# A small vision transformer block on one core: the feed-forward product in the second pass, and the order of mask and product matmuls in the shifted scores

**Trace summary.** The page is one execution under the profiler, slowest core; times in us unless marked ns, Lnnn a source line. Parts: engine busy times, 40 slices in busy tenths (PEclk is TensorE's granted clock), DMA queues, the critical chain, the costliest instruction groups (busy, mean ns, idle before and its releaser), DMA issues.

```text
span 325.3 us, 7971 instructions
## 1 busy us (share of the span) xinstructions
PE 288.0 (89%) x3050; PEld 232.8 (72%) x3050; DVE 246.2 (76%) x573; ACT 171.2 (53%) x287; POOL 216.1 (66%) x276
## 2 busy tenths in 40 slices
PE   6799999999999999999999999999999999435552
PEld 3767688788779878888887887798788767223331
DVE  2447577878778788787787787787877856689995
ACT  4347764763773575566647637735744552053320
POOL 4435867877977976886788679678664863144651
PEclk9589999999999999999999999999999999855555
DMA  7703030020030020110200200200000000001224
GB/s 231 236 21 86 0 87 4 2 84 2 2 87 2 19 67 3 49 39 2 86 0 2 86 3 2 85 2 2 4 0 2 2 0 2 0 3 56 57 63 123
DMA packets 7888, 13.03 MB, mean 40 GB/s; under 512 B 1310, under 2 KB 4139, under 8 KB 7851
## 3 DMA queue, kind: packets, MB, share of 16 engines
q1 hardware_dynamic: 7850, 12.53, 13.0%
HBM read 10.10 MB, written 2.42 MB: 39 GB/s over the span
## 4 chain that ended last, share of the span: by engine, by line
PE 69%; issue 8%; ACT 7%; POOL 7%; DVE 3%; DMA 3%; SPq 1%; POOLq 0%; ACTq 0%
PE bank L364 12%; PE scores L477 10%; PE bank L412 10%; PE scores L470 6%; PE bank L440 5%; PE bank L491 5%; PE scores L507 5%; PE bank L401 5%; POOL y_fp L903 4%; PE scores L512 4%; DMA x_sb<-x_groups 3%; PE bank L522 2%; ACT ln_high L648 2%; POOL h L909 1%; PE bank L381 1%
## 5 line engine op out<-in xcount | busy, mean ns | idle before, releaser
L864 POOL TENSOR_TENSOR probs_low<-probs,probs_high 111x888 f16<-111x888 f32 (+1 forms) x44 | 79.6, 1828 | 12.4 <-ACT probs_high L694 12.4
L994 DVE TENSOR_REDUCE row_max<-scores 111x8 f32<-111x888 f32 (+1 forms) x44 | 46.1, 1049 | 12.6 <-PE scores L512 12.4
L694 ACT ACTIVATE probs<-scores 111x888 f32<-111x888 f32 (+1 forms) x44 | 39.6, 900 | 10.9 <-PE scores L477 10.9
L825 POOL TENSOR_TENSOR var_eps<-mean_var,eps_col 111x1 f32<-111x1 f32 (+1 forms) x44 | 8.7, 197 | 51.6 <-DVE mean_var L1008 27.5
L694 ACT ACTIVATE probs_high<-scores 111x888 f16<-111x888 f32 (+1 forms) x44 | 39.8, 905 | 0.0
L364 PE MATMUL bank<-w_tok_high,x_high 128*111 128x256 f32 (+1 forms) x120 | 35.3, 294 | 0.5 <-DVE h L951 0.5
L364 PE MATMUL bank<-w_tok_low,x_high 128*111 128x256 f32 (+1 forms) x120 | 33.7, 281 | 0.0
L364 PE MATMUL bank<-w_tok_high,x_low 128*111 128x256 f32 (+1 forms) x120 | 33.7, 281 | 0.0
L842 POOL TENSOR_TENSOR x_low<-x_sb,x_high 128x666 fp32r<-128x666 f32 (+1 forms) x20 | 31.4, 1572 | 2.8 <-ACT x_high L629 2.8
L1027 DVE TENSOR_REDUCE weighted<-bank 111x68 f32<-111x204 f32 (+1 forms) x88 | 27.5, 362 | 5.8 <-PE bank L401 5.8
L629 ACT ACTIVATE x_high<-x_sb 128x666 fp32r<-128x666 f32 (+1 forms) x22 | 16.1, 737 | 24.1 <-PE bank L364 18.0
(11 more groups left out here) (142 smaller groups left out, 817.5 us busy)
## 6 DMA issues: line engine op xcount, KB each, us to landing
x_sb<-x_groups SPq DMA_DIRECT2D x22, 333.0 KB, 3.0
out<-h SPq DMA_DIRECT2D x10, 192.0 KB
w_tok_sb<-w_tok SPq DMA_DIRECT2D x2, 384.0 KB, 4.5
out<-h SPq DMA_DIRECT2D x10, 30.0 KB
w_k_sb<-w_k SPq DMA_DIRECT2D x1, 256.0 KB, 8.2
w_q_sb<-w_q SPq DMA_DIRECT2D x1, 256.0 KB, 8.2
w_v_sb<-w_v SPq DMA_DIRECT2D x1, 256.0 KB, 8.5
w_ffn_sb<-w_ffn SPq DMA_DIRECT2D x1, 256.0 KB, 7.3
```

Source lines behind the costliest of these rows:

```text
L694: ins = act.activation(dst[:, :, 0:n].rearrange("p (j s) t -> p j s t", j=2), scores[b][0:n, :, 0:4 * ROWS].rearrange("p j (s t) -> p j s ...
L864: pool.tensor_tensor(slots_of(probs_low, b, n), probs[0:n, part, 0:n], slots_of(probs_high, b, n), ALU.subtract).then_inc(probs_low_ready, 1)
L994: dve.tensor_reduce(row_max[0:n, b * 8:(b + 1) * 8].rearrange("p (j s) -> p j s", j=2), scores[b][0:n, :, 0:4 * ROWS].rearrange("p j (s t) ...
```

**Old kernel.**

| | before |
|---|---|
| median of 3 runs (lowest to highest) | 327.29 us (325.12 to 328.11) |
| profiled execution: time, span | 327.12 us, 325.3 us |
| TensorE (PE) busy, share of the span | 288.0 us, 89% |
| VectorE (DVE) | 246.2 us, 76% |
| ScalarE (ACT) | 171.2 us, 53% |
| GpSimd (POOL) | 216.1 us, 66% |
| granted TensorE clock, mean | 0.917 |

**Task.**

```python
h = patches @ W_tok.T + b + pos                     # and the class token ahead
x = layernorm(h)
q, k, v = x @ Wq.T, x @ Wk.T, x @ Wv.T              # 16 heads of 16, each times 256 ** -0.5
s = where(causal, q @ k.T * 16 ** -0.5, -inf)
h = h + (softmax(s) @ v) @ Wproj.T * 256 ** -0.5
y = layernorm(h)
scale = min(448 / max|y|, 448)                      # over all tokens; the weight likewise
y8, w8 = fp8(y * scale), fp8(W_ffn * w_scale)       # rounded to float8_e4m3
ffn = bf16((y8 @ w8.T) / (scale * w_scale) + bias)
out = h + ffn
```

**Modification.** In the shifted scores the mask and maximum matmuls of both halves (`b` = 0 and 1, eight each) are issued before the products of either half. In the second pass GpSimd has no part any more. ScalarE scales each pair twice, once by a further 2 to the 20th, and VectorE takes the magic number's bits from that copy with one AND and OR; the lower bound is applied in the two operations that use the number, and the rounding gives the negated value, for which the factor of the unscaling is negated too. The ffn product is made turned (the weight is the stationary side, output features on the partitions), ScalarE adds the bias as a column for each partition and writes bf16, TensorE turns the result of the neighbouring, previous pair back while the present one is copied, and VectorE adds it to `h` out of PSUM for every pair. The bias is loaded as two columns of 128 instead of as rows.

```diff
+MAGIC_SHIFT = 2.0 ** 20
+SMALLEST = 1.5 * 2.0 ** 14
...
-            sp.dma_start(ffn_bias_sb[:, :], ffn_bias).then_inc(late_weights_loaded, 16)
+            sp.dma_start(bias_cols[:, :], ffn_bias[0:1, :].rearrange("o (c p) -> p (o c)", p=128), allow_slow_non_contiguous=True).then_inc(late_weights_loaded, 16)
...
@@ -470,6 +465,7 @@
                         pe.matmul(scores[b][:, s // 4, (s % 4) * ROWS:(s % 4 + 1) * ROWS],
                                   aux_keys_wide[:, at:at + WIDE], aux_bf[:, :],
                                   start=(s % 4 == 0), stop=False, skip_group_check=True)
+                for b in range(2):
                     for half in range(HALVES):
                         for k, (ks, qs) in enumerate(products):
...
@@ -589,7 +585,7 @@
                 pe.matmul(bank[0][:, 0:rows], amax_col[0:rows, n:n + 1].to_broadcast([rows, 128]),
                           ident_sb[0:rows, 0:rows], start=True, stop=True).then_inc(amax_spread, 1)

-            def ffn_pair(u, p):
+            def turn_rounded(u, p):
                 pe.wait_ge(y_rounded, u + 1)
                 turned = bank[p][:, :].bitcast(BF16)
                 for k in range(2):
@@ -598,13 +594,35 @@
                         mm = pe.transpose(turned[:, s:s + ROWS], y_fp8[p][:, k, c * 128:(c + 1) * 128],
                                           ident_bf[0:ROWS, 0:ROWS])
                 mm.then_inc(y_turned, 1)
+
+            def ffn_products(u, p):
+
                 pe.wait_ge(y_t_copied, u + 1)
                 wait(pe, ffn_ready, u - 1)
+                y_t = y_fp8_t[p][:, :, :].rearrange("p (k c) t -> p c k t", k=2)
+                for half in range(HALVES):
+                    for c in range(HALVES):
+                        mm = pe.matmul(scores[p][:, 0, half * 2 * ROWS:(half + 1) * 2 * ROWS],
+                                       w_fp8[:, c, half * 128:(half + 1) * 128], y_t[:, c, :, 0:ROWS],
+                                       start=(c == 0), stop=(c == HALVES - 1))
+                mm.then_inc(ffn_done, 1)
+
+            def turn_ffn(u, p):
+
+                pe.wait_ge(ffn_ready, u + 1)
+                wait(pe, residual_added, u - 1)
+                back = scores[p][:, 1, :].bitcast(BF16)
                 for k in range(2):
                     for c in range(HALVES):
-                        mm = pe.matmul(scores[p][0:ROWS, 0, k * DIM:(k + 1) * DIM], y_fp8_t[p][:, 2 * k + c, 0:ROWS],
-                                       w_fp8[:, c, :], start=(c == 0), stop=(c == HALVES - 1))
-                mm.then_inc(ffn_done, 1)
+                        s = (2 * k + c) * 128
+                        mm = pe.transpose(back[0:ROWS, s:s + 128], ffn_t[p][:, c, k, :], ident_bf[:, :])
+                mm.then_inc(ffn_turned, 1)
+
+            def ffn_pair(u, p):
+                turn_rounded(u, p)
+                if u > 0:
+                    turn_ffn(u - 1, 1 - p)
+                ffn_products(u, p)

             def await_qk_weights():
...
             pass_two(ffn_pair)
+            turn_ffn(PAIRS - 1, (PAIRS - 1) % 2)
...
@@ -743,13 +761,25 @@

             def scale_pair(u, p):
                 wait(act, y_summed, u - 1)
+                act.activation(y_shifted[p][:, :], normed[:, 2 * u:2 * u + 2, :].rearrange("p g d -> p (g d)"), ACT.Copy,
+                               scale=shift_scale[0:ROWS, :])
                 act.activation(y_scaled[p][:, :], normed[:, 2 * u:2 * u + 2, :].rearrange("p g d -> p (g d)"), ACT.Copy,
                                scale=fp8_scale[0:ROWS, 1:2]).then_inc(y_scaled_done, 1)

-            def copy_turned_and_scale(u, p):
+            def add_bias(u, p):
+
+                act.wait_ge(ffn_done, u + 1)
+                wait(act, ffn_turned, u - 1)
+                for c in range(HALVES):
+                    ins = act.activation(ffn_t[p][:, c, :, :], scores[p][:, 0, c * 2 * ROWS:(c + 1) * 2 * ROWS].rearrange("p (k t) -> p k t", k=2),
+                                         ACT.Identity, bias=bias_cols[:, c:c + 1], scale=unscale[:, 0:1])
+                ins.then_inc(ffn_ready, 1)
+
+            def ffn_step(u, p):
                 copy_turned(u, p)
                 if u + 3 < PAIRS:
                     scale_pair(u + 3, 1 - p)
+                add_bias(u, p)
...
-            act.wait_ge(scale_step, 7)
+            act.wait_ge(shift_scale_ready, 1)
             for u in range(3):
                 scale_pair(u, u % 2)
-            pass_two(copy_turned_and_scale)
+            act.wait_ge(x_scale_ready, 1)
+            pass_two(ffn_step)
...
-            def round_pair(u, p):
-
-                pool.wait_ge(y_summed, u + 1)
-                wait(pool, y_turned, u - 1)
-                pool.tensor_tensor(y_fp8[p][:, :, :].rearrange("p g d -> p (g d)"), y_sum[p][:, :], y_magic[p][:, :],
-                                   ALU.subtract).then_inc(y_rounded, 1)
-
-            def add_residual(u, p):
-                pool.wait_ge(ffn_ready, u + 1)
-                hu = h[:, 2 * u:2 * u + 2, :]
-                pool.tensor_tensor(hu, ffn[p][:, :, :], hu, ALU.add).then_inc(pool_sums, 1)
-
-            def round_and_add(u, p):
-                round_pair(u, p)
-                if u - 3 in POOL_SUMS:
-                    add_residual(u - 3, 1 - p)
-
-            pool.wait_ge(h2_added, GROUPS)
-            pass_two(round_and_add)
...
@@ -1194,30 +1205,26 @@

             def exponents(u, p):
                 dve.wait_ge(y_scaled_done, u + 1)
-                wait(dve, y_rounded, u - 1)
-
-                upper = y_scaled[p][:, :].bitcast(I16).rearrange("p (d two) -> p d two", two=2)[:, :, 1:2]
+                upper = y_shifted[p][:, :].bitcast(I16).rearrange("p (d two) -> p d two", two=2)[:, :, 1:2]
                 dve.tensor_scalar(y_magic[p][:, :].bitcast(I16).rearrange("p (d o) -> p d o", o=1), upper,
-                                  0x7F80, None, ALU.bitwise_and).then_inc(y_exponent, 1)
-
-            def magic_numbers(u, p):
+                                  0x7F80, 0x0040, ALU.bitwise_and, ALU.bitwise_or).then_inc(y_exponent, 1)
+
+            def add_magic(u, p):
                 dve.wait_ge(y_exponent, u + 1)
-                fp8_magic(y_magic[p][:, :], y_magic_done)
-
-            def add_magic(u, p):
-
-
-                dve.wait_ge(y_magic_done, u + 1)
-                dve.scalar_tensor_tensor(out=y_sum[p][:, :], in0=y_scaled[p][:, :], scalar=-FP8_MAX,
-                                         in1=y_magic[p][:, :], op0=ALU.max, op1=ALU.add).then_inc(y_summed, 1)
-
-            def add_bias(u, p):
-                dve.wait_ge(ffn_done, u + 1)
-                wait_sums(dve, u - 2)
-                dve.scalar_tensor_tensor(out=ffn[p][:, :, :], in0=scores[p][0:ROWS, 0, :].rearrange("p (g d) -> p g d", g=2),
-                                         scalar=unscale[0:ROWS, 0:1],
-                                         in1=ffn_bias_sb[:, :].rearrange("p (o d) -> p o d", o=1).to_broadcast([ROWS, 2, DIM]),
-                                         op0=ALU.mult, op1=ALU.add).then_inc(ffn_ready, 1)
+                dve.scalar_tensor_tensor(out=y_sum[p][:, :], in0=y_magic[p][:, :], scalar=SMALLEST, in1=y_scaled[p][:, :],
+                                         op0=ALU.max, op1=ALU.add).then_inc(y_summed, 1)
+
+            def round_pair(u, p):
+                dve.wait_ge(y_summed, u + 1)
+                wait(dve, y_turned, u - 1)
+                dve.scalar_tensor_tensor(out=y_fp8[p][:, :, :].rearrange("p g d -> p (g d)"), in0=y_magic[p][:, :], scalar=SMALLEST,
+                                         in1=y_sum[p][:, :], op0=ALU.max, op1=ALU.subtract).then_inc(y_rounded, 1)
+
+            def add_residual(u, p):
+                dve.wait_ge(ffn_turned, u + 1)
+                hu = h[:, 2 * u:2 * u + 2, :]
+                back = scores[p][:, 1, :].bitcast(BF16)[0:ROWS, 0:2 * DIM].rearrange("p (g d) -> p g d", g=2)
+                dve.tensor_tensor(hu, back, hu, ALU.add).then_inc(residual_added, 1)

             inside = {0: scale_weights, 2: weight_exponents, 4: weight_magic, 6: weight_sums, 8: round_weights}
             pass_one(dve, step, {-4: low_tok_weights, -2: largest_weight})
@@ -1226,36 +1233,27 @@
             dve.tensor_reduce(amax_col[0:ROWS, 1:2], group_amax[:, :], AX_X, ALU.max).then_inc(col_ready, 1)
             spread_amax(1, ROWS)
             make_scale(1)
+            dve.tensor_scalar(shift_scale[:, :], fp8_scale[:, 1:2], MAGIC_SHIFT, None, ALU.mult).then_inc(shift_scale_ready, 1)
             invert_scale(1)
             exponents(0, 0)
-            magic_numbers(0, 0)
             add_magic(0, 0)
+            round_pair(0, 0)
             dve.wait_ge(scale_step, 8)
-            dve.tensor_tensor(unscale[:, :], fp8_unscale[:, 1:2], fp8_unscale[:, 0:1], ALU.mult).then_inc(x_scale_ready, 1)
-
-            def add_residual(u, p):
-                dve.wait_ge(ffn_ready, u + 1)
-                hu = h[:, 2 * u:2 * u + 2, :]
```

(43 more changed lines are left out.)

**Outcome.** Run time went up by 5.5%.

| | before | after |
|---|---|---|
| median (lowest to highest) | 326.94 us (325.12 to 328.11), 4 runs | 344.56 us (342.74 to 347.42), 4 runs |
| ratio, 95% interval | | 1.0548 (1.0496 to 1.0599) |
| profiled execution: time, span | 327.12 us, 325.3 us | 345.83 us, 343.9 us |
| TensorE busy | 288.0 us | 297.7 us |
| granted TensorE clock, mean | 0.917 | 0.872 |

The kernel is 5.5% slower; 325.7 us had been predicted. Ratios leave out executions over 1.5% above the fastest of the same kernel: one of the four of the last experiment, and two of the four of the one before it, whose executions are all listed.

What follows compares the result with a forecast made beforehand. It took the second pass as paced by a VectorE and GpSimd loop, then VectorE, and the first as nearly limited by TensorE. 327.3 - 3.3 (second pass) + 1.7 (first pass) = 325.7 us, range 321.5 to 329.0.

Steps and rivals of the forecast that it cites:

- The exponentials come 0.4 us later, and this reaches the chain in one step of two: First pass: eight more mask matmuls delay the first half's products 0.4 us; hidden in the other step by ScalarE's queries.
- Each group gains 0.15 us of TensorE by one change less between masks and products: First pass: each group loses one change between mask and product matmuls, saving TensorE some 0.15 us.
- the forecast was 2.5 us, taken down to 1.7 us: First pass: net +0.25 us per two groups, by ten, about 2.5 us lost, "perhaps less, say 1.7".
- masks that cost nothing: First pass: case in which the new mask order may cost nothing, giving 322 to 323 us in all.
- its worst case: First pass: 0.4 us reaches the chain in all 22 groups, 8.8 us lost, 332.8 us; slower by over 1% 0.09.
- The second pass gives back 3.3 us: Second pass: without GpSimd, 5.6 us saved over ten intervals, less end costs and some stalls, leaves 3.3 us less.
- 2.65 forecast: Second pass: a pair takes 2.5 us of VectorE plus a short wait for the turned-back product, 2.65 us.
- the 5.6 us that were put down before stalls were taken off: Second pass: ten intervals at 2.65 us a pair instead of 3.21 us give back 5.6 us.

Runs made afterwards that it cites:

- the last experiment: Kernel before with an unread ScalarE copy of 768 columns ahead of each group's exponentials, order of matmuls untouched; 357.40 us, ratio 1.0930.
- the one before it: Kernel before with an unread ScalarE copy of 512 columns ahead of each group's exponentials, order of matmuls untouched; median 342.88 us.

**Why the prediction was wrong.**

**The main cause.** 325.7 us had been predicted; 344.6 us were measured, against 326.9 us before. Nearly all of the first pass is made of 21 steps, each from the shifted scores of one group to those of the next, of two alternating kinds (11.02 and 11.77 us before). The change makes these steps 22.2 us longer in all, and 18.2 of these come from time at the lower clock; short idle times of TensorE bring on all but 2.9 of the 18.2. With the mask matmuls of both halves ahead of all products, TensorE does the shifted scores in 2.00 us instead of 2.60 us, the exponentials start 0.39 us later, and TensorE then idles 0.7 us in the long and 1.1 us in the short kind of step, most of it in the wait for the exponentials ahead of the plain scores; before, it idled 0.07 and 0.27 us a step, and hardly ever there. At the full clock the later exponentials cost 4.0 us. But the granted clock also went from 2.4 to 1.2 GHz for a part of 9 of the 21 steps, and these took 18.2 us beyond like steps at 2.4 GHz. The first of the nine, 2.9 us, is a fall near the start such as the kernels without these gaps also have; the other eight, 15.3 us, go to the gaps, and about as much came back when they were filled (14.7 us). The new order of masks and products alone, in the old kernel, took 348.9 us against 327.1 us. With the idle time filled by four or three unread matmuls a step the whole change took 329.9 us instead of 344.6 us, at 2.4 GHz from the second step on. With the old order and the exponentials held back so that TensorE idled 0.8 to 0.9 us a step, the clock fell too, and the kernel took 357.4 us against 325.9 us. TensorE was busy for 233.1 of the 237.1 us of these steps before, so what it does at the lower clock makes the pass longer.

The Trainium skill, "TensorE: Matmul & The Clock Gate", section "A second HAM failure mode: psum-queue depth-cycling", tells of a kernel in which TensorE, as it cycles through PSUM banks, "micro-idles between MM groups frequently enough that HAM oscillates" (MM is a matmul, HAM the clock gate), and in which going back and forth between the two clock levels costs throughput. Here it is a wait for ScalarE that makes TensorE idle, and the traces agree on what follows: mean granted clocks of 0.76, 0.86 and 0.87 in a step, with single gaps of at most 0.8 us.

**The exponentials come 0.4 us later, and this reaches the chain in one step of two: right.** The delay measured 0.39 us; the short step grew by 0.38 us, and the long one not at all.

**Each group gains 0.15 us of TensorE by one change less between masks and products: wrong in size and in kind.** The gain was 0.60 us, 0.49 us of it from products of the two halves that run side by side. It shortened nothing, as TensorE then stood waiting; the long step stayed at 11.77 us where 0.15 us less had been forecast. The sum for the first pass at full clock came to 4.0 us lost; the forecast was 2.5 us, taken down to 1.7 us without a reason. For masks that cost nothing the forecast's terms give 327.3 less 3.3, which is 324.0 us; the 322 to 323 us that it gave come out only if the gain of 0.15 us is counted besides.

The Trainium skill, "TensorE: Matmul & The Clock Gate", section "Part 3: Packing small matmuls — row/col tiling", says that matmuls of 32 rows on different row groups run concurrently. The trace agrees: the 24 products of a group, on two pairs of row groups, take 1.12 us (60.42 to 61.54) when nothing stands between the halves, and took 1.61 us in two parts.

**The step that failed.** The prediction added up waits as if the clock were a constant: it took the delay of 0.4 us that "reaches the chain" at its face value, and its worst case too (the delay in all 22 groups, 332.8 us) was a sum of delays. The clock was thereby put at nothing, and it cost 15.3 us. It didn't ask how much idle time TensorE would have in a step, though the profile before showed the clock at its upper level in a first pass in which TensorE had almost none (11.70 of 11.77 us busy).

**The second pass gives back 3.3 us: nearly right.** It took 36.64 us instead of 39.45 us, 2.8 us less, and alone, with the old order of masks and products, it brought 327.1 to 324.7 us. Late in the pass a pair of groups costs 2.68 us (2.65 forecast) instead of 3.21 us. The ten intervals between the roundings gave 3.5 us (30.14 to 26.68 us) and not the 5.6 us that were put down before stalls were taken off, because the old pass had not yet slowed to 3.21 us in its first pairs. The first rounding starts 0.4 us later after the largest value, and from the start of the last rounding to the end it takes 0.3 us more, with one turn more and a shorter rounding.

**What to carry to other kernels.**

Before work is reordered on a TensorE that is busy throughout, find for each new wait how long it will stand, and ask what its clock did in stretches with that much idle time; here waits that lengthened the first pass by 4 us cost 15 us more through the clock. Work that gets shorter ahead of a wait for another engine buys nothing and widens the gap; for the two halves' products side by side to pay, the exponentials would have to start earlier, which no run here tried. Where the gap can't be closed, a few unread matmuls in it are nearly free (the short step stayed at 11.40 us, the long one went from 11.77 to 11.91 us) and took the loss of the whole change from 17.6 to 2.8 us.

**What the runs showed of the hardware.**

- The clock falls although TensorE never stands for more than 0.8 us at a time in the steps of the first pass. In the kernel before with its exponentials held back by an unread copy of 512 columns on ScalarE, the traced execution had 0.59 and 0.67 us of idle time in its two kinds of step and kept the upper level from the second step on; two of the four executions took 339.04 and 339.91 us at a mean clock of 0.917, the other two 345.84 and 351.15 us at 0.899 and 0.885. With a copy of 768 columns (0.79 and 0.88 us of idle time) all four had mean clocks of 0.869 to 0.883.
- Matmuls of 32 rows on other rows of the array start while earlier ones still run, across the boundary between two accumulations: 24 product matmuls and 16 mask matmuls took 2.00 us together, and 2.60 us with the masks in two parts.
- In the kernel before, some operations of VectorE took longer while GpSimd was at work. The same operation in the second pass took 0.29 us while GpSimd was idle and 1.12 us beside its rounding (287.17 to 288.44), and it ended 0.15 us after that:

```profile
286.01 0.29 DVE L1138 TENSOR_SCALAR y_magic<-y_magic 111x512 bf16<-111x512 bf16 x1
...
287.17 1.27 POOL L903 TENSOR_TENSOR y_fp<-y_sum,y_magic 111x512 bf16<-111x512 f32 x1 [5.21 <-DVE y_sum L1211]
287.47 1.12 DVE L1138 TENSOR_SCALAR y_magic<-y_magic 111x512 bf16<-111x512 bf16 x1
```

The residual sum of two SBUF tiles took 0.69 us with GpSimd idle (319.71 and 321.64), 0.87 us when it began beside GpSimd's own residual sum (296.50), and 1.09 us when it began beside the rounding (317.93). The change takes away both this operation and GpSimd's part, so no run shows what each was worth. The Trainium skill, "GPSIMD Engine Reference", section "1. Specifications", says that GpSimd shares its SBUF interfaces with VectorE, and that VectorE instructions with two SBUF inputs, or in a mode that uses both ports, contend with it; the rows of the residual sum agree, and which mode the operation of 0.29 us ran in no row shows.
